# Reordered first loads, eight more warm-up matmuls, and an interleaved last norm in an 8-core masked-attention and message-passing kernel

## The edit

The second weight group, the value weights and the first mask tile get other places in their queues. POOL copies the identity blocks as soon as the identity has landed and then issues the first mask tile; the second waits for quarter 3 as before. ACT issues the second weight group only after its table load and once quarter 1 has landed. SP issues the value weights after its first-head-1 copies of piece 1. There are 60 warm-ups in place of 52. In the last norm DVE no longer finishes a group before it begins the next, and it normalises tiles 6 and 7 itself, where ACT did tile 6 before.

```diff
--- before.py
+++ after.py
@@ -33,7 +33,7 @@
 PAIRS = NT // 2
 UNITS = H * NT
 OCTETS = UNITS // OCT
-WARM_UPS = 52
+WARM_UPS = 60
 RING = 4
 LAG = 3
 PV_STEP = LAG + OCT
@@ -264,6 +264,8 @@
                 for j, part in enumerate(stack_parts(kind, g)):
                     if (j % 2 == 1) == by_pool:
                         eng.dma_start(dst[j * DH:(j + 1) * DH, 1, first:end].bitcast(F32), part[DH:2 * DH, first:end].bitcast(F32)).then_inc(landed, 16)
+                if i == 1 and not by_pool:
+                    eng.dma_start(wv_sb[:, :, :], wvT).then_inc(wv_in, 16)
 
         def stack(eng, by_pool, after_head):
 
@@ -321,7 +323,6 @@
                 load(xT_sb[:, i, :, :], xT[:, i, :, :], xT_in[i])
             load(ident[:, :], ident_in, ident_in_sem)
             load(xT_sb[:, 3, :, :], xT[:, 3, :, :], xT_in[3])
-            load(wv_sb[:, :, :], wvT, wv_in)
 
             stack(sp, False, lambda n: None)
             stack_late(sp, False)
@@ -335,10 +336,10 @@
             load(w_sb[:, :, :], wijT, w_in)
 
             for first, end in LAST_GROUPS:
-                if end < NT:
+                if end < NT - 1:
                     sp.wait_ge(normed2, end)
                 else:
-                    sp.wait_ge(last_normed, 1)
+                    sp.wait_ge(last_normed, end - (NT - 2))
                 sp.dma_start(out[:, first:end, :], rows[:, first:end, :]).then_inc(out_sent, 16)
             sp.wait_ge(out_sent, len(LAST_GROUPS) * 16)
 
@@ -352,14 +353,14 @@
             pool.wait_ge(zeroed, 1)
             pool.tensor_copy(eyes[:, :], warm_up[0:DH, 0:1].broadcast_to([DH, EYE_BLOCKS * DH])).then_inc(eye_made, 1)
             pool.wait_ge(half_made, 1)
+            pool.wait_ge(ident_in_sem, 16)
+            pool.wait_ge(eye_made, 1)
+            for blocks in (eyes[:, 2 * DH:4 * DH], eyes[:, 7 * DH:11 * DH]):
+                twice = blocks.rearrange("p (b n) -> p b n", b=2)[:, :, 0:DH]
+                pool.tensor_copy(twice, ident[0:DH, 0:DH].unsqueeze(1).broadcast_to([DH, 2, DH])).then_inc(eye_made, 1)
             for t in range(2):
-                pool.wait_ge(xT_in[2 * t + 1], 16)
                 if t == 1:
-                    pool.wait_ge(ident_in_sem, 16)
-                    pool.wait_ge(eye_made, 1)
-                    for blocks in (eyes[:, 2 * DH:4 * DH], eyes[:, 7 * DH:11 * DH]):
-                        twice = blocks.rearrange("p (b n) -> p b n", b=2)[:, :, 0:DH]
-                        pool.tensor_copy(twice, ident[0:DH, 0:DH].unsqueeze(1).broadcast_to([DH, 2, DH])).then_inc(eye_made, 1)
+                    pool.wait_ge(xT_in[3], 16)
                 pool.dma_start(first_adj[t], adj[t * P:(t + 1) * P, :]).then_inc(adj_in[t], 16)
 
             def adj_after(n):
@@ -431,10 +432,10 @@
             act.dma_start(bqk_sb[:, :, :], bqk).then_inc(bias_in, 16)
             act.dma_start(wqk_sb[:, 0, 1, :, :], wqk[:, 0, 1, :, :]).then_inc(first_wq_in, 16)
             act.dma_start(xT_sb[:, 2, :, :], xT[:, 2, :, :]).then_inc(xT_in[2], 16)
-            act.dma_start(wqk_sb[:, 1, :, :, :], wqk[:, 1, :, :, :]).then_inc(wqk_in[1], 16)
-
             act.wait_ge(zeroed, 1)
             act.activation(table_loader[:, :], warm_up[:, 0:1], ACT.Exp).then_inc(table_loaded, 1)
+            act.wait_ge(xT_in[1], 16)
+            act.dma_start(wqk_sb[:, 1, :, :, :], wqk[:, 1, :, :, :]).then_inc(wqk_in[1], 16)
             act.dma_start(bv_sb[:, :], bv.rearrange("(a n) -> a n", a=1).broadcast_to([P, D])).then_inc(wv_in, 16)
             act.wait_ge(bias_in, 16)
 
@@ -535,15 +536,17 @@
                 act.wait_ge(moments2_made, end)
                 act.activation(std[:, first:end], moments[:, first:end, 1], ACT.Sqrt, bias=eps[:, :]).then_inc(std_made, 1)
 
-            def last_normalise(n):
+            def last_normalise(n, t):
 
                 act.wait_ge(shift_made, n + 1)
+                act.activation(rows[:, t, :], rows[:, t, :], ACT.Identity, bias=shift[:, t:t + 1], scale=rstd[:, t:t + 1]).then_inc(normed2, 1)
+
+            for n in range(len(LAST_GROUPS) - 2):
+                last_deviation(n)
                 for t in range(*LAST_GROUPS[n]):
-                    act.activation(rows[:, t, :], rows[:, t, :], ACT.Identity, bias=shift[:, t:t + 1], scale=rstd[:, t:t + 1]).then_inc(normed2, 1)
-
-            for n in range(len(LAST_GROUPS) - 1):
-                last_deviation(n)
-                last_normalise(n)
+                    last_normalise(n, t)
+                    if t == NT - 4:
+                        last_deviation(n + 1)
             last_deviation(len(LAST_GROUPS) - 1)
 
         @block.vector
@@ -730,14 +733,28 @@
                 nc.vector.scalar_tensor_tensor(out=shift[:, first:end], in0=moments[:, first:end, 0], scalar=-1.0, in1=rstd[:, first:end],
                                                op0=ALU.mult, op1=ALU.mult).then_inc(shift_made, 1)
 
-            for n in range(len(LAST_GROUPS)):
+            def last_normalise(t):
+                nc.vector.tensor_scalar(rows[:, t, :], rows[:, t, :], moments[:, t, 0:1], rstd[:, t:t + 1],
+                                        ALU.subtract, ALU.mult).then_inc(last_normed, 1)
+
+
+            pairs, one, last = len(LAST_GROUPS) - 2, len(LAST_GROUPS) - 2, len(LAST_GROUPS) - 1
+            for n in range(pairs):
                 last_add(n)
                 last_statistics(n)
-                last_reciprocal(n)
-                if n < len(LAST_GROUPS) - 1:
+                if n < pairs - 1:
+                    last_reciprocal(n)
                     last_shift(n)
-            nc.vector.tensor_scalar(rows[:, NT - 1, :], rows[:, NT - 1, :], moments[:, NT - 1, 0:1], rstd[:, NT - 1:NT],
-                                    ALU.subtract, ALU.mult).then_inc(last_normed, 1)
+            last_add(one)
+            last_reciprocal(pairs - 1)
+            last_shift(pairs - 1)
+            last_statistics(one)
+            last_add(last)
+            last_reciprocal(one)
+            last_statistics(last)
+            last_normalise(NT - 2)
+            last_reciprocal(last)
+            last_normalise(NT - 1)
 
         @block.tensor
         def _(pe):
```

## The computation

```python
def _L0_gnn_ref(h, adj, Wq, bq, Wk, bk, Wv, bv, Wo, bo):
    q = split_heads(h @ Wq.T + bq)          # 8 heads of 32
    k = split_heads(h @ Wk.T + bk)
    v = split_heads(h @ Wv.T + bv)
    scores = jnp.einsum('bhqd,bhkd->bhqk', q, k) / np.sqrt(32)
    scores = jnp.where((adj == 0)[None, None, :, :], -jnp.inf, scores)
    out = jnp.einsum('bhqk,bhkd->bhqd', softmax(scores), v)
    return merged_heads(out) @ Wo.T + bo

def _L1_gnn_ref(x, adj, W, b):
    Wi, Wj = W[:, :256], W[:, 256:]
    mi = jnp.einsum('bkd,od->bko', x, Wi)
    mj = jnp.einsum('bkd,od->bko', x, Wj)
    a = adj.astype(x.dtype)
    return a.sum(axis=1)[None, :, None] * (mi + b) + jnp.einsum('ij,bjo->bio', a, mj)

x = _layernorm(x + _L0_gnn_ref(x, adj, ...), axis=-1)   # x: (8, 1024, 256) f32, adj: (1024, 1024) int32
x = _layernorm(x + _L1_gnn_ref(x, adj, ...), axis=-1)
```

## The kernel as it stood

| what | value |
|---|---|
| time, median of 2 runs | 212.05 us (211.7 to 212.4) |
| the profiled execution's own time | 208.95 us |
| its span, slowest core (core 3) | 207.0 us |
| spans of the 8 cores | 202.6 to 207.0 us |
| granted clock over the span, core 3 (other cores) | 0.982 (0.982 to 0.997) |
| PE busy | 195.2 us (94%) |
| ACT busy | 149.5 us (72%) |
| DVE busy | 140.9 us (68%) |
| POOL busy | 61.0 us (29%) |

### Profiler output for the unedited kernel

One profiled execution on the slowest core, in us unless ns is written; L12 is line 12 of the kernel. 1 busy time (PEld: TensorE's weight loads), 2 busy tenths in 40 slices (PEclk: granted clock), 3 DMA queues, 4 the chain that ended last, 5 costly groups with the idle time before them and its releaser, 6 DMA issues.

```text
span 207.0 us, 4189 instructions; the slowest of 8 cores (202.6 to 207.0 us)
## 1 busy us (share of the span) xinstructions
PE 195.2 (94%) x1582; PEld 150.1 (73%) x1582; DVE 140.9 (68%) x290; ACT 149.5 (72%) x278; POOL 61.0 (29%) x111
## 2 busy tenths in 40 slices
PE   8779999999998999999999999999999999999980
PEld 8556898976675777777677777767786767799970
DVE  0114977598979798899786767979668661261683
ACT  2204788897995999989997699999779893111462
POOL 1155439639400082031131001311910144512000
PEclk9969999999999999999999999999999999999996
DMA  5996898998999200000000000000199400000022
GB/s 94 179 221 159 195 187 180 262 272 211 165 245 252 96 0 3 0 0 3 0 0 3 2 2 3 0 0 3 35 305 301 173 0 3 3 0 0 2 105 101
DMA packets 9219, 19.47 MB, mean 94 GB/s; under 512 B 2192, under 2 KB 3664, under 8 KB 9072
## 3 DMA queue, kind: packets, MB, share of 16 engines
q0 software_dynamic: 3968, 10.16, 21.6%
q1 hardware_dynamic: 4368, 8.13, 14.6%
q10 hardware_dynamic: 864, 0.92, 1.7%
HBM read 12.52 MB, written 1.05 MB: 66 GB/s over the span
## 4 chain that ended last, share of the span: by engine, by line
PE 67%; ACT 10%; DMA 9%; DVE 8%; SPq 3%; issue 1%; ACTq 1%; DVEq 0%
PE bank L876 20%; PE pv L864 11%; PE scores L889 11%; PE bank L795 7%; DMA xT_sb<-xT_dram 5%; ACT ring L516 4%; DMA q_stack<-w_sb 4%; PE bank L748 4%; PE scores L898 4%; PE bank L760 3%; SPq L297 3%; PE bank L775 3%; DVE ring L643 2%; PE pv L748 2%; ACT probsT L501 2%; ACT probsT L505 1%
## 5 line engine op out<-in xcount | busy, mean ns | idle before, releaser
L643 DVE CUSTOM_DVE_ANT_0 ring<-scores,mask 128x1024 f32<-128x1024 f32 x64 | 77.1, 1211 | 2.8 <-PE scores L889 2.6
L876 PE MATMUL bank<-ident,ring 128*128 128x128 f32 x512 | 77.5, 277 | 0.9 <-DVE probsT L667 0.4
L516 ACT ACTIVATE ring<-ring,low 128x1024 f32<-128x1024 f32 x64 | 73.6, 1150 | 5.1 <-DVE low L643 5.1
L876 PEld LDWEIGHTS bank<-ident,ring 128*128 128x128 f32 x512 | 59.6, 140 | 21.5 <-issue 12.6
L889 PE MATMUL scores<-k_stack,q_stack 128*128 128x512 f32 x128 | 59.0, 475 | 0.5 <-DVE low L643 0.5
L501 ACT ACTIVATE probsT<-bank 128x512 f32<-128x512 f32 x64 | 38.1, 595 | 9.0 <-PE bank L876 7.1
L667 DVE COPY probsT<-bank 128x512 f32<-128x512 f32 x42 | 28.9, 688 | 11.6 <-PE bank L876 11.2
L864 PE MATMUL pv<-probsT,v_rows 128*32 128x256 f32 x512 | 34.1, 385 | 0.2
L889 PEld LDWEIGHTS scores<-k_stack,q_stack 128*128 128x128 f32 x128 | 23.7, 190 | 1.5 <-DVE low L643 1.0
L381 POOL TENSOR_TENSOR guard<-sums,recip 128x8 f32<-128x8 f32 x8 | 1.6, 204 | 77.0 <-DVE recip L676 77.0
L864 PEld LDWEIGHTS pv<-probsT,v_rows 128*32 128x32 f32 x512 | 13.7, 109 | 13.4 <-issue 7.3
(11 more groups left out here) (93 smaller groups left out, 214.9 us busy)
## 6 DMA issues: line engine op xcount, KB each, us to landing
q_stack<-adjT_dram POOLq DMA_DIRECT2D x4, 512.0 KB, 7.2
k_stack<-adjT_dram POOLq DMA_DIRECT2D x4, 512.0 KB, 13.1
mask<-adj_dram POOLq DMA_DIRECT2D x6, 256.0 KB, 8.3
k_stack<-k_parts SPq DMA_DIRECT2D x8, 128.0 KB, 4.9
k_stack<-k_parts POOLq DMA_DIRECT2D x8, 128.0 KB, 5.1
rows<-x_dram SPq DMA_DIRECT2D x1, 1024.0 KB, 11.8
xT_sb<-xT_dram SPq DMA_DIRECT2D x3, 256.0 KB, 6.4
q_stack<-parts POOLq DMA_DIRECT2D x8, 96.0 KB, 4.4
```

The costliest lines, as they stand in the source:

```text
L516: act.activation(ring[:, e % RING, :], ring[:, e % RING, :], ACT.Exp, bias=low[:, e:e + 1], scale=-1.0, accum_out=sums[:, e // OCT % 2, e ...
L643: nc.vector.tensor_tensor_reduce(ring[:, e % RING, :], scores[:, e % 2, :], mask[:, query_tile(e), :], -SCALE, 3e38, ALU.add, ALU.min, low ...
L876: mm = nc.tensor.transpose(banks[bank][:, c * P:(c + 1) * P], ring[:, t % RING, k * P:(k + 1) * P], ident[:, :])
```

## Measured

Run time went up by 0.65%.

| | before | after |
|---|---|---|
| median of all runs, us | 211.58 (42 runs, 206.64 to 214.37) | 210.05 (43 runs, 208.49 to 212.29) |
| ratio, after to before | | 1.0065, 95% interval 1.0037 to 1.0094 |
| the profiled execution's own time, us | 208.95 | 209.0 |
| its span on the slowest core, us | 207.0 | 207.0 |
| mean of its eight cores' spans, us | 204.8 | 204.7 |

What follows compares the result with a forecast made beforehand. The prediction took the head as bound by the arrival of x, then a chain of waits almost wholly through TensorE. Gains 2.6 - 0.3 + 0.7 = 3.0 us gave 209.0 us, range 207.0 to 211.4.

Steps and rivals of the forecast that it cites:

- A gain of 2.6 us, which TensorE's later work keeps.: Head: first scores start about 16.3 us instead of 18.89 us; later TensorE work keeps the 2.6 us but for about 0.3 us.
- the chain of waits of before, from the third projection piece on, runs almost wholly through TensorE: After the head: from the third projection piece on, the waits were read as running almost wholly through TensorE; no size given.
- The size of the gain at the first scores: Head: third piece 1.9 us earlier and 1.7 us shorter, 3.6 us; part lost, leaving 2.6 us at the first scores.
- The eight more warm-ups: Head, before the first projection piece: they close most of the 0.91 us gap there.
- The second weight group: Head: issued at about 8 us, takes 6 us, lands at 14 to 15 us, needed ahead of the last spread.
- the case for the other side: Head: second weight group again takes 10.9 us, lands at 19 us, holds first scores to 20.5 us; time 213.5 us.
- The value weights: TensorE's work after the first scores: waiting on the value weights costs about 0.3 us.
- The last norm: Tail, third group's moments to last normalise: 4.35 us, interleaved to DVE's own 3.6 us, so 0.7 us goes.

## Afterwards

### Why the prediction was wrong

**The outcome and its main cause.** 209.0 us was predicted, 3.0 us below the 212.05 us of the two executions at hand. The mean span of a core did not move (205.5 us for either kernel), and the ratio of the times is 1.0065. The gain at the first scores is lost right behind them, in the wait for the copies that stack head 1. (A unit is one head by 128 queries; the first two are head 0, the third is the first of head 1.) After the change the first scores start 1.3 us earlier (mean of eight cores), and on seven of eight cores TensorE then waits 0.4 to 3.1 us for these copies, so that the third unit starts no earlier: at 21.2 us, against 20.5 and 22.2 us in two executions with the head of before. The copies wait for bytes in the DMA engines: with 768 KB of loads left out of the changed kernel the wait is gone on every core, the third unit starts 2.1 us earlier, and a core's span is 1.75 us shorter (three executions, against the changed kernel at another time). The change itself adds to the traffic just there. It issues the second weight group, the value bias and the value weights 4 to 10 us later; a core's traffic falls from 191 to 153 GB/s between 8 and 14 us and rises from 199 to 241 GB/s between 14 and 21 us, where the DMA engines' mean share goes from 0.82 to 1.00. By the mean spans the new head costs 0.6 us (plus or minus 0.3), which takes back what the new order of the last norm gives.

How much of the wait is due to the moved loads and how much was there already stays open. The value weights or the second weight group alone, put back early, did not bring the third unit forward (21.8 us both), 512 of the 768 KB left out belong to a mask tile that the change did not move, and with all loads where they were before one core with early first scores waited 3.8 us. The eight more warm-ups and the earlier copies of the identity were not run by themselves.

**"A gain of 2.6 us, which TensorE's later work keeps."** This is the step that failed. The prediction let the time follow the start of the first unit's scores. They are not the gate of what follows; the third unit's are, and its operands come by DMA. In the kernel before this was mostly hidden, as the first scores were late enough: the distance from the first unit's scores to the third's was 3.5 to 3.6 us on six of eight cores, and two waited 0.2 and 0.4 us. After the change its median was 6.0 us. The trace of before listed the copies at about 4 us to landing; the prediction didn't ask what they would take with the weights and the value bias issued beside them. It was 6.4 us for the last of them on the slowest core.

The step rested on the reading that the chain of waits of before, from the third projection piece on, runs almost wholly through TensorE. Its slowest core's page has less than that:

```profile
PE 67%; ACT 10%; DMA 9%; DVE 8%; SPq 3%; issue 1%; ACTq 1%; DVEq 0%
```

About half of the DMA share is one more copy, from 53.42 to 61.99 us in that chain. It is the wait near 60 us at which, with the 768 KB left out, TensorE stood for up to 2.6 us, and part of the 2.4 us won at the first transposes was gone by the last matmul (1.2 us left).

**The size of the gain at the first scores** was right in kind and off in size by core. From the slowest core of before to the slowest of after it was 3.9 us, more than the 2.6 us forecast; in the mean of eight cores 1.3 us. The prediction took the slowest core for all. Only three cores of before had run the third piece at a reduced clock (about 3.6 us instead of 2.0 us), with a mean span of 206.3 us against 203.8 us of the other five. After the change one core has that drop and two have a new one in the value projection, behind the wait for head 1 (3.3 and 3.0 us instead of 1.95 us), and the other five stand at 203.9 us. By these two executions the change gave nothing to a core without a drop. The eight more warm-ups were to close most of the 0.91 us gap ahead of the first piece; from slowest core to slowest core it went to 0.48 us.

**The second weight group** was expected to land at 14 to 15 us and to hold the last spread. On the slowest core it was issued at 7.52 us, took 2.8 us to land (2.8 to 4.8 us over the eight cores) where 6 us had been taken, and was used at 12.33 us without a wait. That loss did not come, and neither did the case for the other side that was built on it.

**The value weights** were priced at 0.3 us of waiting at their own projection. On the slowest core that projection followed the third unit's scores without a wait. Putting the weights in either other place left the third unit within 0.7 us of where it was, so their place alone is not what costs. Their bytes were left out only together with those of the mask tile, so their own part is not known.

**The last norm** was forecast at 0.7 us. From the last matmul to the end of the last normalise it went from 3.87 to 2.86 us, 1.0 us. DVE's operations had been summed to 3.6 us for the stretch from the third group's moments to the last normalise, which then took 3.34 us. From the last normalise to the end of the span, by the same eight cores, the mean went from 2.5 to 2.7 us, so 0.8 us is left; with the last norm changed alone the mean span per core was 0.6 us (plus or minus 0.3) below before.

The account of the two profiled executions closes (means of eight cores): first transposes 0.9 us later (0.6 us by the third unit, 0.3 us by the reduced clock on two cores), from there to the last matmul 0.2 us less, the norm 1.0 us less, the stores 0.2 us more. Together 0.1 us less: 204.8 and 204.7 us. One execution places the first transposes only roughly: with the head of before and the new norm they stood at 24.7 us. The 0.6 us (plus or minus 0.3) that the head costs rests on the mean spans, 44 executions of the changed kernel against 11 with the new norm alone, taken at different times and without one of the latter at 235.74 us.

### What to carry to other kernels

When loads are reordered, ask of each transfer moved back what it will share the DMA engines with, and find the next wait behind the one that is removed. Look for it in the rows of the cores that reach it first: two cores of the kernel before showed it at 0.2 and 0.4 us. In this kernel other places in the queues did not move it, and fewer bytes did. On eight cores read the rows of every core: a wait or a clock drop of the slowest one is not the state of all, and a change may trim the spread while the mean stays.

### What the runs showed of the hardware

- The place of a load in its queue did not decide when copies issued near it landed. With the value weights in front of the third piece's copies or behind them in SP's queue, the third unit started at 21.2 us; with 768 KB less, from the queues of SP and POOL, at 19.1 us. The Trainium skill, page "DMA: Bandwidth & Descriptors", section "Issuing engines are not separate DMA queues", says that transfers of all issuing engines run on the same 16 DMA engines and interleave. As far as they go, the runs agree.
- With all eight cores loading, a core's traffic from 14 to 21 us was 241 GB/s in the mean at a share of 1.00, and 193 GB/s at 0.82 with the two loads left out.
- One short idle time can cost twice. On core 0 of the changed kernel, a wait of 2.33 us was followed by a value projection at a reduced clock, 3.3 us instead of 1.95 us. On core 4 the wait at the same place was 3.1 us and the projection stayed at 1.95 us. What decides between the two, no run here shows.
